# A graph attention layer on eight cores: first load of x in two larger DMAs, last unit alone transposed by TensorE, and the last programs reordered

## The diff under test

The first group's x is loaded by two DMAs of two chunks each, with a host layout that puts a partition's chunks side by side (4 KB per partition in a load), instead of four of one chunk. Unit 14 now goes the way of the units before it, and only unit 15 is transposed by TensorE. The remainders of the last rows of x move from VectorE to GpSimd; the results of graphs 8 to 11 and their stores come last on VectorE and SyncE; the last two stores of ScalarE are issued by SyncE; the order of the last work on TensorE, ScalarE, VectorE and GpSimd is new. At the start ScalarE evicts the second key projection before the third value weight instead of after it.

```diff
     LAST = NU - 1
-    FIRST_T = LAST - 1
+    FIRST_T = LAST
     BLK = 32
...
+        def x_count(g, c):
+            return 16 * (g // 2 + 1 - (g % 2 == 0 and c % 2))
         def v_batch(u, slot):
...
                     sp.wait_ge(xT_lo_ready, KC * (g - 2) + c - 1)
-                sp.dma_start(x_staged(g, c), xT[g, c]).then_inc(x_loaded[g % 2][c], 16)
+                sp.dma_start(x_staged(g, c), xT[g, :, c, :]).then_inc(x_loaded[g % 2][c], 16)
+            def load_first_x(pair):
+                sp.dma_start(probsT[:, 2 * HC * pair:2 * HC * (pair + 1), :].rearrange("p h q -> p (h q)"),
+                             xT[0, :, 2 * pair:2 * (pair + 1), :].rearrange("p c t -> p (c t)")
+                             ).then_inc(x_loaded[0][2 * pair], 16)
...
             def store(b):
-                sp.wait_ge(normed, b + 1 if b < FINAL else FINAL + (b - FINAL) // 2 + 1)
+                if b < FINAL:
+                    sp.wait_ge(normed, b + 1)
+                else:
+                    sp.wait_ge(normed if b % 2 else final_normed, (FINAL if b % 2 else 0) + (b - FINAL) // 2 + 1)
                 sp.dma_start(out[b], row_cells(b)).then_inc(rows_stored[row_slot(b)], 16)
...
             load_weight(K, Wk, 0)
-            for c in range(KC):
-                load_x(0, c)
+            load_first_x(0)
+            load_first_x(1)
             load_weight(Q, Wq, 0)
...
                     load_rows(u + 1)
-                if o_batch(u - 1, A) is not None:
+                if u < LAST - 1 and o_batch(u - 1, A) is not None:
                     store(o_batch(u - 1, A))
...
                     load_x(2, 1)
-                if o_batch(u - 1, B) is not None:
+                if u < LAST - 1 and o_batch(u - 1, B) is not None:
                     store(o_batch(u - 1, B))
...
                         load_rows(b)
-            store(FINAL - 1)
-            for b in range(FINAL + 1, NB, 2):
+            for b in range(FINAL - GB, FINAL):
+                store(b)
+            for b in (FINAL, FINAL + 1, FINAL + 3, FINAL + 2):
                 store(b)
...
                                         ALU.pow).then_inc(rstd_ready, 1)
+            def rows_low(b):
+                pool.wait_ge(rows_hi_ready, b - FINAL + 1)
+                hi, lo = row_parts(b)
+                nc.gpsimd.tensor_tensor(lo, row_cells(b), hi.bitcast(F32),
+                                        ALU.subtract).then_inc(rows_lo_ready, 1)
...
                     normalise(u, 3)
-                for b in o_batches(u + 1) if u < FIRST_T else ():
+                for b in o_batches(u + 1) if u < LAST - 1 else ():
                     add_bo(b)
...
                         plain_mask(i)
-                if u == FINAL + 1:
-                    for b in range(FINAL - 1, NB):
-                        add_bo(b)
+            for b in range(FINAL - 1, NB):
+                add_bo(b)
+            rows_low(FINAL)
+            rows_low(FINAL + 1)
             inverse_deviation(FINAL - 2)
+            rows_low(FINAL + 2)
+            rows_low(FINAL + 3)
             inverse_deviation(FINAL - 1)
...
             def xT_high(g, c):
-                act.wait_ge(x_loaded[g % 2][c], 16 * (g // 2 + 1))
+                act.wait_ge(*((x_loaded[0][c - c % 2], 16) if g == 0 else (x_loaded[g % 2][c], x_count(g, c))))
                 upto(act, q_done, KC * (g - 1))
...
             w_high(V, 1)
+            k_out(1)
             w_high(V, 2)
-            k_out(1)
             w_high(V, 3)
...
                 evict_v(u, B)
-            for b in range(FINAL, NB):
-                rows_high(b)
             oT_high(LAST - 2)
             exps(LAST, 0)
-            probsT_out(LAST - 1, 0)
-            probsT_out(LAST - 1, 1)
             exps(LAST, 1)
-            probsT_out(LAST - 1, 2)
-            probsT_out(LAST - 1, 3)
+            rows_high(FINAL)
+            rows_high(FINAL + 1)
+            exps(LAST, 2)
             oT_high(LAST - 1)
-            exps(LAST, 2)
             exps(LAST, 3)
+            rows_high(FINAL + 2)
+            rows_high(FINAL + 3)
             for i in range(GB):
...
                 final_result(b)
-                act.wait_ge(final_normed, (b - FINAL) // 2 + 1)
-                act.dma_start(out[b], row_cells(b)).then_inc(rows_stored[row_slot(b)], 16)
...
                                         ALU.add).then_inc(y_added, 1)
-
-            def rows_low(b):
-                dve.wait_ge(rows_hi_ready, b - FINAL + 1)
-                hi, lo = row_parts(b)
-                nc.vector.tensor_tensor(lo, row_cells(b), hi.bitcast(F32),
-                                        ALU.subtract).then_inc(rows_lo_ready, 1)
...
                     turn(u, 0)
-                    result_of(u - 1, B)
+                    if u < LAST - 1:
+                        result_of(u - 1, B)
                     inverse_sums(u, 2)
...
                     inverse_sums(u, 3)
-                    result_of(u, A)
+                    if u < LAST - 1:
+                        result_of(u, A)
                     turn(u, 2)
-            normalise(LAST - 1, 0)
-            normalise(LAST - 1, 1)
-            result_of(LAST - 2, B)
-            residual_of(LAST - 1, B)
-            normalise(LAST - 1, 2)
-            normalise(LAST - 1, 3)
-            result_of(LAST - 1, A)
             oT_low(LAST - 2)
...
             masked_scores(LAST, 1)
+            turn(LAST - 1, 3)
+            masked_scores(LAST, 2)
+            masked_scores(LAST, 3)
             maxima(LAST, 1)
+            maxima(LAST, 2)
+            maxima(LAST, 3)
+            residual(FINAL - 1)
+            normalise(LAST, 0)
             statistics_of(LAST - 1, B)
-            residual(FINAL - 1)
-            masked_scores(LAST, 2)
-            maxima(LAST, 2)
-            masked_scores(LAST, 3)
-            maxima(LAST, 3)
+            normalise(LAST, 1)
+            oT_low(LAST - 1)
             moments_of(FINAL - 1)
             mean_and_variance(FINAL - 1)
-            result_of(LAST - 1, B)
-            normalise(LAST, 0)
-            oT_low(LAST - 1)
-            for b in range(FINAL, NB):
-                rows_low(b)
-            normalise(LAST, 1)
-            result(FINAL - 1)
             normalise(LAST, 2)
             normalise(LAST, 3)
+            for b in range(FINAL - GB, FINAL):
+                result(b)
             oT_low(LAST, 0)
...
             output_projection(FINAL - 1)
-            probs_transposed(LAST - 1, 0)
-            probs_transposed(LAST - 1, 1)
             pe.wait_ge(o_lo_ready, LAST - 1)
             output_projection(FINAL, None, (0, 1))
-            probs_transposed(LAST - 1, 2)
-            probs_transposed(LAST - 1, 3)
+            pe.wait_ge(masked, GB * NU)
+            output_projection(FINAL + 1, None, (0, 1))
+            output_projection(FINAL + 2, None, (0, 1))
             attention_out(LAST - 1)
-            pe.wait_ge(masked, GB * NU)
-            for b in range(FINAL + 1, NB):
-                output_projection(b, None, (0, 1))
-            for b in range(FINAL, NB):
-                output_projection(b, None, (2,))
+            output_projection(FINAL + 3, None, (0, 1))
+            output_projection(FINAL, None, (2,))
+            output_projection(FINAL + 1, None, (2,))
             probs_transposed(LAST, 0)
             probs_transposed(LAST, 1)
-            add_rows(FINAL)
+            output_projection(FINAL + 2, None, (2,))
             probs_transposed(LAST, 2)
             probs_transposed(LAST, 3)
+            add_rows(FINAL)
+            output_projection(FINAL + 3, None, (2,))
             attention_out(LAST, 0)
...
         own = slice(core * per_core, (core + 1) * per_core)
-        xT = x[own].reshape(per_core // GB, GB * S, KC, P).transpose(0, 2, 3, 1)
+        xT = x[own].reshape(per_core // GB, GB * S, KC, P).transpose(0, 3, 2, 1)
         arrays = {"xT": xT, "x": x[own], "adj": adj[own], **shared}
```

## What the kernel has to compute

```python
x = layernorm(x + attention(x, adj))      # x: 128 graphs x 128 nodes x 512, fp32

def attention(x, mask):                   # 16 heads of 32
    q, k, v = heads(x @ Wq + bq), heads(x @ Wk + bk), heads(x @ Wv + bv)
    scores = einsum("bhqd,bhkd->bhqk", q, k) / sqrt(32)
    scores = where(mask[:, None] == 0, -inf, scores)
    out = einsum("bhqk,bhkd->bhqd", softmax(scores, axis=-1), v)
    return out.transpose(0, 2, 1, 3).reshape(b, s, 512) @ Wo + bo
```

## The kernel as it stood

| what | before |
|---|---|
| time, median of 3 runs | 239.77 us (239.57 to 240.36) |
| the profiled execution: time, span of its slowest core | 238.87 us, 237.1 us |
| TensorE matmuls busy | 224.8 us, 95% |
| VectorE busy | 188.3 us, 79% |
| ScalarE busy | 165.0 us, 70% |
| GpSimd busy | 123.1 us, 52% |
| chain that ended last, share of TensorE | 87% |

### Profiler output for the unedited kernel

One profiled execution on the slowest core, in us unless ns is written; L12 is line 12 of the kernel. 1 busy time (PEld: TensorE's weight loads), 2 busy tenths in 40 slices (PEclk: granted clock), 3 DMA queues, 4 the chain that ended last, 5 costly groups with the idle time before them and its releaser, 6 DMA issues.

```text
span 237.0 us, 5415 instructions; the slowest of 8 cores (236.2 to 237.1 us)
## 1 busy us (share of the span) xinstructions
PE 224.8 (95%) x1860; PEld 181.0 (76%) x1860; DVE 188.3 (79%) x356; ACT 165.0 (70%) x624; POOL 123.1 (52%) x143
## 2 busy tenths in 40 slices
PE   7699999999999999999999999999999999999970
PEld 7578787778887878787887878787878878776750
DVE  2448899958797969997987769997977769899572
ACT  4567999886977967658493948567493938877412
POOL 1050634774747678756467466836267469412021
PEclk9999999999999999999999999999999999999997
DMA  6999452199756664486655535262459416111104
GB/s 145 294 292 336 134 122 59 35 210 290 187 127 157 161 163 141 138 210 174 162 136 143 118 83 124 99 142 86 93 140 243 105 33 147 44 48 44 44 3 178
DMA packets 27964, 33.14 MB, mean 140 GB/s; under 512 B 3232, under 2 KB 19616, under 8 KB 27936
## 3 DMA queue, kind: packets, MB, share of 16 engines
q1 hardware_dynamic: 27648, 32.26, 51.6%
q10 hardware_dynamic: 288, 0.52, 0.6%
HBM read 13.90 MB, written 4.19 MB: 76 GB/s over the span
## 4 chain that ended last, share of the span: by engine, by line
PE 87%; DVE 3%; DMA 3%; ACT 3%; issue 1%; ACTq 1%; SPq 1%; POOL 1%; POOLq 0%
PE pT_bank L858 35%; PE kq_bank L858 33%; PE scores L921 7%; PE oy_bank L954 6%; DMA probsT<-xT 3%; PE scores L858 3%; PE oy_bank L858 2%; ACT probs L516 1%; ACT probsT L524 1%; PE pT_bank L932 1%; ACTq L620 1%; PE scores L994 1%; ACT rows L543 1%; DVE moments L712 1%; DVE probs L682 1%
## 5 line engine op out<-in xcount | busy, mean ns | idle before, releaser
L516 ACT ACTIVATE probs<-probs,neg_max 128x128 f32<-128x128 f32 x256 | 99.1, 393 | 7.7 <-DVE neg_max L655 7.7
L380 POOL TENSOR_TENSOR probs<-probs,inv_sum 128x512 f32<-128x512 f32 x56 | 59.4, 1065 | 73.8 <-DVE inv_sum L667 73.7
L516 ACT ACTIVATION_READ_ACCUMULATOR probs<-probs,neg_max 128x1 f32 x256 | 49.3, 193 | 0.0
L655 DVE TENSOR_REDUCE neg_max<-probs 128x4 f32<-128x512 f32 x64 | 43.9, 686 | 2.2
L647 DVE TENSOR_TENSOR probs<-scores,mask_add 128x512 f32<-128x512 f32 x64 | 43.1, 673 | 1.5 <-PE scores L921 1.5
L674 DVE STREAM_TRANSPOSE turned_probs<-probs 128x512 f32<-128x512 f32 x56 | 38.8, 693 | 2.7 <-POOL probs L380 1.9
L490 ACT ACTIVATE k_all<-kq_bank,bias_cols 128x512 f32<-128x512 f32 x16 | 11.0, 687 | 32.1 <-PE kq_bank L858 32.0
L858 PE MATMUL kq_bank<-xT_hi,wk_hi 128*128 128x512 f32 x64 | 26.6, 416 | 2.0 <-DVE xT_lo L632 1.9
L858 PE MATMUL pT_bank<-wv_hi,xT_hi 128*128 128x512 f32 x64 | 25.4, 397 | 0.0
L858 PE MATMUL kq_bank<-xT_lo,wk_hi 128*128 128x512 f32 x64 | 25.2, 394 | 0.0
L858 PE MATMUL pT_bank<-wv_lo,xT_hi 128*128 128x512 f32 x64 | 25.0, 391 | 0.0
(11 more groups left out here) (127 smaller groups left out, 437.3 us busy)
## 6 DMA issues: line engine op xcount, KB each, us to landing
probsT<-turned_probs SPq DMA_DIRECT2D x112, 128.0 KB, 2.7
rows<-x SPq DMA_DIRECT2D x16, 256.0 KB, 4.3
result<-rows SPq DMA_DIRECT2D x14, 256.0 KB, 2.2
x_raw<-xT SPq DMA_DIRECT2D x8, 256.0 KB, 3.4
probsT<-xT SPq DMA_DIRECT2D x4, 256.0 KB, 5.1
adj_in<-adj SPq DMA_DIRECT2D x16, 64.0 KB, 5.0
probs<-Wv SPq DMA_DIRECT2D x4, 256.0 KB, 8.0
rows<-xT SPq DMA_DIRECT2D x4, 256.0 KB, 8.3
```

Source lines behind the costliest of these rows:

```text
L380: nc.gpsimd.tensor_tensor(probs[two][:, heads(i), :], probs[two][:, heads(i), :], inv_sum[:, two, heads(i)].unsqueeze(2).broadcast_to([P, ...
L516: last = nc.scalar.activation(probs[two][:, h, :], probs[two][:, h, :], ACT.Exp, bias=neg_max[:, two, h:h + 1], accum_out=exp_sum[:, two, ...
L655: nc.vector.tensor_reduce(neg_max[:, two, heads(i)], probs[two][:, heads(i), :], axis=AX_X, op=ALU.max, negate=True).then_inc(max_ready, 1)
```

## A guess before measuring

TensorE, working 95% of the span, was taken to bound the kernel, so only the two ends could gain: start 0.7 + tail 1.0 + end 1.1 = 2.8 us, so 237.0 us, range 235.4 to 238.9.

## Measured

The kernel now needs 1.2% more time.

The changed kernel takes 242.59 us (median of 4 runs, 242.34 to 243.81) against 239.84 us before: 1.0124 times as long, 95% interval 1.0091 to 1.0156. It is slower by 2.75 us where 2.8 us less was forecast. The profiled execution took 243.81 us, with a span of 241.8 us on its slowest core, where before had 237.1 us.

A forecast was written before the change was run, and what follows sets the result against it.

The forecast's parts named there:

- the gain at the start: Start of the kernel: earlier issue from two loads of x and a removed eviction wait, 0.7 us in all.
- a saving of 0.9 us of issue time: Start: with two loads of x for four, everything behind them is issued about 0.9 us earlier; 0.3 us counted.
- The 0.7 us for the start: Start: gain from fewer loads and the removed eviction wait, after the early stage has taken some back.
- a wait of 0.71 us: Start: second query projection waited for ScalarE's eviction behind a value weight; moved ahead, the 0.71 us wait goes.
- The tail: Last units and last stores: 1.0 us from unit 14 and row remainders, 1.1 us from the stores.
- 1.0 for the work of TensorE and the waits: Tail: unit 14 loses 16 TensorE transposes and a ScalarE wait; new waits leave 1.0 of some 2.7 us.
- 1.1 for the stores: End: with SyncE issuing ScalarE's stores, ScalarE's last result starts 1.1 us earlier.
- The way to a slower end that was named: End: four old results on VectorE wait for GpSimd; if 4 us late, end at 240.9 us; slower overall 0.08.

## Review

### Why the prediction was wrong

The main cause of the slower time is the new place of x in memory. A core loads x in four groups of four chunks, a chunk being 256 KB. With the new layout kept and the first group loaded by four requests of one chunk, as before the change, the kernel took 242.68 us, 1.0099 of before (240.29 us on that chip). With the old layout as well, and every other part of the change kept, it took 237.83 us, 0.9898 of before. So the layout alone costs 4.8 us. Two requests for four, in the old layout, cost 2.5 us (240.39 us, 1.0002 of before). The two do not add up: the whole change of the loading costs 5.4 us and hides a gain of 2.46 us. With four requests in the old layout the first chunk of x is there at 4.2 to 4.9 us, in the new layout at 8.1 to 9.6 us, by single chunks or by pairs.

The step that failed is the gain at the start: "the first chunk now lands with the second. I count 0.3 us for this". The forecast took two requests for four as a saving of 0.9 us of issue time, of which the later first chunk would take 0.6 us, and looked at the host layout not at all. What the runs showed:

- Layout. A chunk was 256 KB in one piece; in the new order its 128 pieces of 2 KB lie 8 KB apart over the 1 MB of the whole group. Requests of one chunk each in this layout landed 7.2 to 8.4 us after their issue (medians of the eight cores), 4.7 to 6.0 us in the old one, and once the first chunk was there the others came almost as fast as ScalarE took them. The length of the pieces is not the cause: these were 2 KB as before, and the time was 1.0099 of before.
- Grouping. The prediction saw that the first chunk waits for the second, and priced it too low. The trace before had the landings to price it: ScalarE took the first chunk at 4.24 us and the second at 6.93 us on the profiled core, so the first matmul, at 5.80 us before, could, by these rows, not start before some 8.4 us, when the second chunk's did. In the old layout two requests cost 2.5 us over four. The Trainium skill, "DMA: Bandwidth & Descriptors", section "Why a DMA increments its semaphore by 16 and not by 1", says that only the full count of a request means that its data has landed; the traces agree, the two chunks of a pair are converted one right after the other. The same page of the Trainium skill, section "Bandwidth", advises requests of 1 MiB and more for three quarters of the peak rate, from loads that GpSimd issued; here, with requests of 512 KB from SyncE, the larger requests were no gain, since the first consumer waits for the landing of its request and not for the rate.
- Clock. TensorE sat idle for 3.9 to 5.3 us before its first real matmul, and that matmul took 0.76 or 0.77 us on all eight cores, as at 1.2 GHz, where 0.47 us is usual at 2.4 GHz. On the profiled core the granted clock was at the lower level until 15.9 us. No step of the prediction had this. With 28 warm-up matmuls instead of 10, everything else as changed, the stretch from the first real matmul to the first scores took 9.3 instead of 11.2 us (means of the eight cores), so the low clock is some 1.9 of the 4.7 us by which the first scores came later (21.7 against 17.0 us). The time fell by some 1.5 us only, while TensorE's waits between 60 and 110 us grew from 1.0 to 1.9 us (means of the eight cores).
- Later groups. Not seen either. With only groups 1 to 3 in the new layout, their loads took 4.6 instead of 3.3 us, and TensorE waited for the moves of the probabilities behind them, up to 1.07 us on a core. In the time that is some 1.0 us (0.9940 against 0.9898 of before), a size that the overlapping intervals leave uncertain.

The 0.7 us for the start also stood on a wait of 0.71 us that ended with ScalarE's eviction. In the changed kernel no core has it, but before it was there on two of the eight cores only (0.71 and 0.52 us on cores 3 and 7); on the others the second query projection followed 1.1 to 1.2 us after the scores, as it does after. And the late start of the changed kernel gave ScalarE more time: with the old loading and the new order, one core still waits 0.24 us there.

The tail came out near its size, and its split did not. It was put at 2.1 us, 1.0 for the work of TensorE and the waits and 1.1 for the stores. With the old loading the new orders gained 2.46 us, and the two profiles show where: from the last unit's scores to the first statistics of the last graphs 22.27 us before and 20.17 us after, 2.1 us; from there to the end 9.64 and 9.06 us, 0.6 us. ScalarE's last result does start 1.1 us sooner after its shift, but from there to the end it took 4.1 us instead of 3.56 us, so half of that was given back behind it. No run took the new orders one by one, so which of them gained the 2.1 us is not shown.

The way to a slower end that was named, VectorE held by four old results that wait for GpSimd, did not happen: they ran from 227.32 to 230.36 us, and the remainder behind them started at 230.56 us, after an idle time of 0.19 us that ended with ScalarE.

### What to carry to other kernels

Before loads are merged, look at two things: when the first piece of data is needed, and which stretch of memory each request draws on. At this kernel's start a first chunk that is small, contiguous and alone in its request was worth more than fewer issues (4.7 us against 0.9 us), and TensorE, idle until it came, lost its clock as well. A wait on the profiled core is a gain only if the other cores have it too, and a change of a host layout touches every later load that uses it.

### What the hardware showed that was not expected

Loads of the same 256 KB, in pieces of 2 KB a partition, landed in 4.7 to 6.0 us (medians of the eight cores) from a contiguous stretch and in 7.2 to 8.4 us from one spread over 1 MB, at the start of the kernel; the loads after 24 us in 2.9 to 3.6 us and in 4.2 to 5.2 us on the profiled cores (2.9 to 4.0 and 3.6 to 5.2 us over all cores). In the spread layout the first request took the time: on the profiled core the four took 8.1 to 8.7 us, all nearly the same, and the three behind the first were in as ScalarE took them, 768 KB in some 2 us. In the contiguous layout the first took 3.7 us and the slowest 7.2 us. So behind the first the spread requests came no slower than the contiguous ones. That fits a cost of the first access to a stretch of memory, which the first request pays for all four; no run tried it, for example with loads that touch the stretch beforehand, nor another distance than 8 KB between the pieces, and the mechanism stays open.

On the profiled core the granted clock of TensorE was 1.2 GHz after an idle time of 3.92 us, and it was at that level until 15.9 us; with warm-up matmuls up to at most 0.70 us before the first real one it did not fall. The record of the granted clock can miss this: on cores 1 and 2 of the changed kernel it stays at 1.00 from 10 to 14 us, while matmuls take 0.63 to 0.77 us until 13.2 and 13.7 us.
